# Two-layer graph network on one core: one-hots of the first layer made further ahead of the sums that are added

## The chip, the cores and the metric

The kernel runs on one core of a Trainium2 chip. The metric is the time of one execution on the device in microseconds (us). Before the change it was 2584.26 us, the median of 3 runs (2582.92 to 2584.93).

## The reference

x holds 6250 nodes with 128 features, edge_attr 206250 edges with 128 features, sorted by destination node dst; src are the source nodes. All is float32.

```python
h = relu(layernorm(x))
sums = segment_sum(edge_attr, dst); counts = segment_sum(1, dst)
x = x + softplus(concat([h, sums / max(counts, 1), global_feats[0]]) @ W.T) - log(2)
h = relu(layernorm(x))
q, k, v = h @ Wq.T, h @ Wk.T, h @ Wv.T
scores = sum(q[dst] * k[src]) / sqrt(128)
alpha = softmax of scores over the edges of each dst
x = x + relu(segment_sum(v[src] * alpha, dst) @ Wp.T + bp + h)
```

## The kernel before

**Two stages.** The first stage computes the first layer for all nodes and writes h of the second layer to a table in DRAM (`h_table`). The second stage goes over the edges again, gathers rows of that table and does the attention. Only the first stage is touched; the second starts when all of `h_table` is written (every engine waits for `h2_stored` or for work that follows from it).

**Groups and rounds.** The edges are cut into 124 groups of 128 x 13 (13 edges in each partition, 832 KB). Because dst is sorted, the edges of one group fall into a window of 56 nodes from a base that is read from `base_i`. Four groups are a round (`RING` = 4, i = 0 to 3), so there are 31 rounds, 0 to 30. For each group g, in the first stage:

- SyncE loads the edges into one of four slots of `rows` once the sums of group g-4 are done.
- VectorE makes the one-hot (`make_onehot`, L1228): for each edge a row of 56 with a one at its node, in one of four slots.
- GpSimd folds the 13 one-hots to 4 in two additions (`add_pairs`, L541 and L545); VectorE adds these up (`sum_onehot`, L1236), which gives the counts' operand.
- TensorE multiplies one-hot by edges (`sums`, L663, 13 products, 26 records) into one of two slots of PSUM tile pB.
- ScalarE copies the result to SBUF (`copy_sums1`, L911).
- TensorE turns the sums and spreads the counts (`turn_sums`, L672 and L673) into one of two slots of PSUM tile pA. It does so for group g-1 behind the sums of group g.
- VectorE adds the turned sums to `sums_norms` at the group's window (`add_sums`, L1245 and L1248). Before the change it adds group g-2 in the step that makes the one-hot of group g. The window's base is loaded into a register ahead of it (`load_base`, L378).

**Node steps.** From round 7 on (`NODE_START`), each round also has the node work of a pair of tiles p = round - 7 (2 x 125 nodes; 25 pairs): GpSimd takes the finished sums (`take_sums`, L564 and L565) and clears them (`clear_sums`, L557); ScalarE makes h1, TensorE turns it (`turn_h1`, L681) and multiplies by the weights (`project`, L690 to L695); VectorE divides by the counts and adds (`make_update`, L1283 to L1292); ScalarE computes the softplus in three operations (`softplus`, L974 to L978); GpSimd adds X (`join_x`, L551); VectorE stores the new X (`add_update`, L1296) and computes the layer-norm statistics (`statistics`, L1303 to L1318); ScalarE takes the root (`root_h2`), VectorE refines it (`scale_h2`, L1272 to L1324), ScalarE makes h2 and stores it to `h_table` (`make_h2`), TensorE turns it (`turn_h2`, L702) and multiplies it by Wqk (`query`, L707).

**What sets the order.** Each engine has one queue written out by hand: in each step i of a round the work of one group, and behind it the node steps that the code names for that i. Semaphores join the queues. An engine that waits holds back all that stands behind. The waits that matter here: `sums` of g waits for the one-hot of g; `make_onehot` of g waits for the sums of g-4 (slot); `turn_sums` of group n waits until group n-2 is added (its slot of pA); `add_sums` of n waits until n is turned; `sum_onehot` waits for `pairs_added`; `add_update` waits for `x_joined`; `project` waits for `sums_taken`.

```python
wait_if(pe, sums_added, n - lag + 1)     # turn_sums, lag = 2
wait_if(dve, sums_ready, used)           # make_onehot, used = g - RING + 1
dve.wait_ge(sums_turned, n + 1)          # add_sums
```

## Time and profile before

| | |
|---|---|
| median of 3 runs | 2584.26 us |
| the profiled execution | 2584.34 us |
| its span | 2582.5 us |
| busy shares: TensorE, VectorE, ScalarE, GpSimd | 85%, 54%, 24%, 67% |
| first stage: from the first one-hot to the start of the second stage | 30.0 to 563.9 us |

The span runs from the first to the last instruction; 1.8 us of the execution lie outside it. The times in the rows are microseconds from the start of the span. PE is TensorE, DVE VectorE, ACT ScalarE, POOL GpSimd. PEclk is the granted clock of TensorE as a share of full speed: 1.00 is 2.4 GHz, 0.50 is 1.2 GHz. In the timeline a row has start, duration, engine, line, operation, out<-in, and in brackets how long the engine was idle before it and what ended that. The tiles h1, h2, update and softp lie in the memory of `onehot`, the one-hots of the first stage in that of `work`, and so the rows name them.

### The profile page before, as it was taken

The page shows a single profiled execution, that of the slowest core. Times are in us where ns is not written, and L with a number is a line of the kernel's source. Part 1 is how long each engine was busy: PE and PEld are TensorE (multiplying, and loading weights), DVE is VectorE, ACT ScalarE, POOL GpSimd, SP SyncE. Part 2 cuts the span into 40 slices and gives each one's busy share as a digit, 9 for nine tenths or more (in the row PEclk, how much of TensorE's full clock was granted, in tenths as well). Part 3 has the DMA queues.
Part 4 walks back from the last instruction along what each step waited for, and adds up shares of the span by engine and source line. Part 5 has one row for each costly group of instructions (what it writes and reads, how often), then busy time and mean ns, then how long its engine had stood idle before and what let it go on. Part 6 is the DMA issues. An engine that isn't in the chain of part 4 may idle for free.

```text
span 2582.5 us, 50602 instructions
## 1 busy us (share of the span) xinstructions
PE 2201.3 (85%) x12445; PEld 2082.2 (81%) x12446; DVE 1382.4 (54%) x2765; ACT 632.5 (24%) x1530; POOL 1737.2 (67%) x1946
## 2 busy tenths in 40 slices
PE   1677777747988888999999999999999999999998
PEld 1566666636888888888888898988988888888888
DVE  2577777733445555555555555555555555555554
ACT  1523323322222222222222222222222222222221
POOL 3354444437777777777777777777777777777772
PEclk8898888865555555555555555555555555555555
DMA  7686556612222222222222222222222222222221
GB/s 163 222 299 215 201 200 209 215 48 55 56 55 54 55 54 54 59 59 59 60 58 58 59 58 58 59 58 58 59 59 58 59 59 57 59 59 58 59 59 29
DMA packets 140741, 227.74 MB, mean 88 GB/s; under 512 B 69644, under 2 KB 99439, under 8 KB 140607
## 3 DMA queue, kind: packets, MB, share of 16 engines
q0 software_dynamic: 50592, 103.71, 15.3%
q1 hardware_dynamic: 77629, 118.97, 14.6%
q10 hardware_dynamic: 12386, 3.73, 0.6%
q14 instruction: 106, 0.87, 0.1%
q8 instruction: 28, 0.46, 0.1%
HBM read 219.86 MB, written 6.42 MB: 88 GB/s over the span
## 4 chain that ended last, share of the span: by engine, by line
PE 37%; POOL 30%; issue 15%; DMA 8%; DVE 4%; ACT 3%; SPq 1%; ACTq 1%; DVEq 0%; POOLq 0%
POOL rows L612 30%; PE pD L825 12%; PE pA L776 8%; PE pB L799 7%; DMA rows<-h_table,srcs 6%; PE pB L663 6%; DMA X<-in_x_dram 2%; DVE work L1228 1%; DVE X L1296 1%; DMA rows<-in_edge_attr_dram 1%; PE pD L693 1%; PE pD L787 1%; POOL onehot L551 1%; PE pD L809 1%; PE pD L815 1%
## 5 line engine op out<-in xcount | busy, mean ns | idle before, releaser
L612 POOL DMA_INDIRECT rows<-h_table,srcs x1581 | 1493.5, 945 | 493.9 <-issue 485.1
L825 PEld LDWEIGHTS pD<-work,rows 128*128 128x128 f32 x3162 | 733.8, 333 | 4.9 <-DVE work L1448 1.3
L825 PE MATMUL pD<-work,rows 128*128 128x56 f32 x3162 | 718.1, 402 | 1.1 <-DVE work L1448 1.1
L1077 ACT ACTIVATE work<-pA 128x512 f32<-128x512 f32 x496 | 256.3, 517 | 1536.4 <-PE pA L776 1532.7
L776 PE MATMUL pA<-ident,rows 128*128 128x128 f32 x1581 | 455.1, 430 | 186.0 <-DMA rows<-h_table,srcs 182.3
L776 PEld LDWEIGHTS pA<-ident,rows 128*128 128x128 f32 x1581 | 313.8, 242 | 216.4 <-issue 168.4
L799 PE MATMUL pB<-QK,work 128*128 x1612 | 358.7, 418 | 0.7 <-ACT work L1077 0.7
L799 PE MATMUL pC<-QK,work 128*128 x1612 | 356.7, 420 | 0.7 <-ACT work L1077 0.7
L799 PEld LDWEIGHTS pB<-QK,work 128*128 128x128 f32 x1612 | 354.1, 333 | 1.1 <-issue 1.1
L799 PEld LDWEIGHTS pC<-QK,work 128*128 128x128 f32 x1612 | 351.3, 333 | 1.1 <-issue 1.1
L663 PE MATMUL pB<-rows,work 128*64 128x128 f32 x3224 | 259.4, 311 | 104.6 <-DVE work L1228 93.6
L663 PEld LDWEIGHTS pB<-rows,work 128*64 128x64 f32 x3224 | 225.1, 157 | 126.5 <-DVE work L1228 82.3
L541 POOL TENSOR_TENSOR work<-work 128x336 f32<-128x336 f32 x124 | 111.0, 895 | 209.0 <-DVE work L1228 205.2
L1418 DVE TENSOR_REDUCE tile_top<-work 128x56 f32<-128x728 f32 x124 | 184.0, 1484 | 4.2
L1452 DVE TENSOR_REDUCE pA<-work 128x56 f32<-128x728 f32 x124 | 184.0, 1484 | 4.2
L1468 DVE TENSOR_TENSOR sums_norms<-sums_norms,pD 128x56 f32 x124 | 26.5, 213 | 262.3 <-PE pD L825 258.1
L1415 DVE TENSOR_TENSOR work<-pC,work 128x728 f32<-128x728 f32 x62 | 56.8, 916 | 168.4 <-PE pC L799 168.4
L1415 DVE TENSOR_TENSOR work<-pB,work 128x728 f32<-128x728 f32 x62 | 56.8, 916 | 163.4 <-PE pB L799 163.4
L1228 DVE TENSOR_TENSOR work<-pC,dst_w 128x728 f32<-128x728 f32 x124 | 113.4, 916 | 8.6 <-issue 5.0
L1425 DVE TENSOR_REDUCE group_top<-pD 56x1 f32<-56x128 f32 x124 | 34.5, 278 | 146.7 <-PE pD L809 144.6
L1406 DVE TENSOR_TENSOR onehot<-pA,dst_w 128x728 f32<-128x728 f32 x124 | 112.2, 905 | 0.0
L1438 DVE TENSOR_TENSOR work<-work,pA 128x728 f32<-128x728 f32 x124 | 112.1, 904 | 0.0
(155 smaller groups left out, 1735.8 us busy)
## 6 DMA issues: line engine op xcount, KB each, us to landing
rows<-in_edge_attr_dram SPq DMA_DIRECT2D x124, 832.0 KB, 5.0
work<-h_table SPq DMA_DIRECT2D x3008, 0.5 KB
rows<-h_table,srcs POOLq DMA_INDIRECT x1581
work<-h_table ACTq DMA_DIRECT2D x960, 0.5 KB
X<-in_x_dram SPq DMA_DIRECT2D x1, 3125.0 KB
h_table<-onehot ACTq DMA_DIRECT2D x25, 125.0 KB
work<-h_table SPq DMA_DIRECT2D x25, 125.0 KB
out_dram<-work SPq DMA_DIRECT2D x25, 125.0 KB
```

The costliest lines, as they stand in the source:

```text
L612: pool.indirect_dma_start(out=rows[:, slot, j, :], out_offset=None, in_=h_table, in_offset=bass.IndirectOffsetOnAxis(ap=srcs[:, slot, j:j ...
L663: mm = pe.matmul(pB[half:half + WS, slot, 0:P], onehot32[:, edge_slot, j, :], rows[:, edge_slot, j, :], start=(j < 2), stop=(j >= J - 2))
L776: mm = pe.transpose(pA[:, 0, a * P:(a + 1) * P], row_tile(rows_slot, half, j), ident[:, :])
L799: mm = pe.matmul(scores_ps[slot][:, j, :], rowsT[:, j, :], QK[:, bass.ds(base, W)], start=True, stop=True)
L825: mm = pe.matmul(agg_ps, row_tile(rows_slot, half, j), probs[:, j, :], start=(j == 0), stop=(j == J - 1))
L1077: act.activation(rowsT[:, a:b, :], pA[:, 0, 0:(b - a) * P].rearrange("p (j e) -> p j e", e=P), ACT.Copy).then_inc(rowsT_ready, 1)
L1228: dve.tensor_tensor(onehot32[:, slot, :, 0:W], iota1_ps.unsqueeze(1).to_broadcast(shape), cols.unsqueeze(2).to_broadcast(shape), ALU.is_eq ...
L1406: dve.tensor_tensor(onehot[:, slot], over_tiles(iota_ps), over_window(cols), ALU.is_equal).then_inc(hot_ready, 1)
L1415: dve.tensor_tensor(masked, scores_ps[slot], unmask, ALU.add).then_inc(masked_ready, 1)
L1418: dve.tensor_reduce(tile_top[:, :], masked.rearrange("p j n -> p n j"), AX.X, ALU.max) \
L1438: dve.tensor_tensor(centred, masked, over_tiles(new_top), ALU.subtract) \
L1452: dve.tensor_reduce(prob_sum, probs.rearrange("p j n -> p n j"), AX.X, ALU.add) \
```

## The change

Four queues are reordered; no operation is added or taken away.

- VectorE: `add_sums` adds group g-4 instead of g-2 in the step of group g. `make_update` of pair p-1 moves from the end of the round before (i = 3) to i = 1; `scale_h2` of pair p-2 stands at i = 2 (before: p-1 at i = 3); `add_update` and `statistics` of p-1 move from i = 1 to i = 3.
- GpSimd: `join_x` and `take_sums` move to i = 3, the latter behind the pair sums.
- TensorE: `turn_h2` of p-2 moves behind `project` (i = 2), `query` becomes that of pair p-3, at i = 0.
- ScalarE: `make_h2`, `store_query`, `root_h2` and `copy_h2T` are moved to match.
- The last steps behind the loops are written out to match, on all four.

```diff
--- before.py
+++ after.py
@@ -566,12 +566,11 @@
 
             def node_round(k, p=None, follow=True):
                 for i in range(RING):
-                    if i == 1 and p is not None and follow:
+                    if i == 3 and p is not None and follow:
                         join_x(p - 1, p - 1)
-                    if i == 2 and p is not None:
-                        take_sums(p, p, (p + NODE_START) * RING)
                     add_pairs(i, k * RING + i, k * RING + (i - RING + 1))
                     if i == 3 and p is not None:
+                        take_sums(p, p, (p + NODE_START) * RING)
                         clear_sums(p, p)
 
             for g in range(RING):
@@ -583,9 +582,9 @@
             with pool.Fori(NODE_START + 1, ROUNDS) as k:
                 node_round(k, k - NODE_START)
             take_sums(PAIRS - 1, PAIRS - 1, G)
+            join_x(PAIRS - 2, PAIRS - 2)
             clear_sums(PAIRS - 1, PAIRS - 1)
-            for p in range(PAIRS - 2, PAIRS):
-                join_x(p, p)
+            join_x(PAIRS - 1, PAIRS - 1)
 
             pool.wait_ge(base_ready, 1)
             wide = load_wide(pool)
@@ -712,14 +711,14 @@
                     sums(i % 2, i, (k + 1) * 16, g, 2)
                     if not first or i > 0:
                         turn_sums((i - 1) % 2, (i - 1) % RING, g - 1, 2)
-                    if i == 0 and lag >= 2:
-                        turn_h2(p - 2)
-                    if i == 1 and lag >= 2:
-                        query(p - 2)
+                    if i == 0 and lag >= 3:
+                        query(p - 3)
                     if i == 1 and p is not None:
                         turn_h1(p)
                     if i == 2 and p is not None:
                         project(p)
+                    if i == 2 and lag >= 2:
+                        turn_h2(p - 2)
 
 
             pe.wait_ge(weight_copied, 7)
@@ -727,15 +726,16 @@
             edge_round(0, first=True)
             with pe.Fori(1, NODE_START) as k:
                 edge_round(k)
-            for p in range(3):
+            for p in range(4):
                 edge_round(p + NODE_START, p, lag=p)
-            with pe.Fori(NODE_START + 3, ROUNDS) as k:
-                edge_round(k, k - NODE_START, lag=2)
+            with pe.Fori(NODE_START + 4, ROUNDS) as k:
+                edge_round(k, k - NODE_START, lag=3)
             turn_sums((G - 1) % 2, (G - 1) % RING, G - 1, 2)
+            query(PAIRS - 4)
+            turn_h1(PAIRS - 1)
+            project(PAIRS - 1)
             turn_h2(PAIRS - 3)
             query(PAIRS - 3)
-            turn_h1(PAIRS - 1)
-            project(PAIRS - 1)
             turn_h2(PAIRS - 2)
             query(PAIRS - 2)
             turn_h2(PAIRS - 1)
@@ -1007,44 +1007,46 @@
                 act.sem_inc(h2_turn, 1)
                 act.activation(QK[:, bass.ds(p * PN, PN)], query_ps, ACT.Copy, scale=SCALE).then_inc(qk_stored, 1)
 
-            def node_round(k, p, lag=2, follow=True):
+            def node_round(k, p, lag=3):
                 copy_sums1(0, k * RING, 2)
                 if lag >= 1:
                     softplus(p - 1)
+                copy_sums1(1, k * RING + 1, 2)
+                copy_h1T(p)
+                if lag >= 3:
+                    store_query(p - 3, p - 3)
+                if lag >= 2:
+                    make_h2(p - 2, p - 2)
+                copy_sums1(0, k * RING + 2, 2)
+                make_h1(p + 1, p + 1)
+                copy_sums1(1, k * RING + 3, 2)
+                if lag >= 1:
+                    root_h2(p - 1)
                 if lag >= 2:
                     copy_h2T(p - 2)
-                copy_sums1(1, k * RING + 1, 2)
-                copy_h1T(p)
-                copy_sums1(0, k * RING + 2, 2)
-                if lag >= 2:
-                    store_query(p - 2, p - 2)
-                if lag >= 1:
-                    root_h2(p - 1)
-                copy_sums1(1, k * RING + 3, 2)
-                if lag >= 1:
-                    make_h2(p - 1, p - 1)
-                make_h1(p + 1, p + 1)
 
             with act.Fori(STATS_DONE, NODE_START) as k:
                 copy_round(k)
             act.wait_ge(weight_copied, 7)
             act.wait_ge(half_made, 1)
             make_h1(0, 0)
-            for p in range(3):
+            for p in range(4):
                 node_round(p + NODE_START, p, lag=p)
-            with act.Fori(NODE_START + 3, ROUNDS) as k:
+            with act.Fori(NODE_START + 4, ROUNDS) as k:
                 node_round(k, k - NODE_START)
+            copy_h1T(PAIRS - 1)
             softplus(PAIRS - 2)
+            store_query(PAIRS - 4, PAIRS - 4)
+            make_h2(PAIRS - 3, PAIRS - 3)
+            root_h2(PAIRS - 2)
             copy_h2T(PAIRS - 3)
-            copy_h1T(PAIRS - 1)
+            softplus(PAIRS - 1)
+            make_h2(PAIRS - 2, PAIRS - 2)
             store_query(PAIRS - 3, PAIRS - 3)
-            root_h2(PAIRS - 2)
-            make_h2(PAIRS - 2, PAIRS - 2)
-            softplus(PAIRS - 1)
+            root_h2(PAIRS - 1)
             copy_h2T(PAIRS - 2)
+            make_h2(PAIRS - 1, PAIRS - 1)
             store_query(PAIRS - 2, PAIRS - 2)
-            root_h2(PAIRS - 1)
-            make_h2(PAIRS - 1, PAIRS - 1)
             copy_h2T(PAIRS - 1)
             store_query(PAIRS - 1, PAIRS - 1)
 
@@ -1256,15 +1258,15 @@
                     make_onehot(i, group_cols(dst_w, g), g - RING + 1)
                     if not first or i >= 1:
                         sum_onehot((i - 1) % RING, g - 1, g - RING + 1)
-                    if not first or i >= 2:
-                        add_sums(i % 2, load_base(dve, g - 2), g - 2)
+                    if not first:
+                        add_sums(i % 2, load_base(dve, g - RING), g - RING)
                     if i == 1 and lag >= 1:
+                        make_update(p - 1)
+                    if i == 2 and lag >= 2:
+                        scale_h2(p - 2)
+                    if i == 3 and lag >= 1:
                         add_update(p - 1, p - 1)
                         statistics(p - 1, p - 1)
-                    if i == 3 and lag >= 1:
-                        scale_h2(p - 1)
-                    if i == 3 and p is not None:
-                        make_update(p)
 
             def newton_root(v, r, work, turn):
 
@@ -1337,13 +1339,15 @@
             dve.tensor_tensor(shift1[:, :], negmean1[:, :], rstd1[:, :], ALU.mult).then_inc(stats_ready, 1)
             with dve.Fori(STATS_DONE, NODE_START) as k:
                 edge_round(k)
-            for p in range(2):
+            for p in range(3):
                 edge_round(p + NODE_START, p=p, lag=p)
-            with dve.Fori(NODE_START + 2, ROUNDS) as k:
-                edge_round(k, p=k - NODE_START, lag=1)
+            with dve.Fori(NODE_START + 3, ROUNDS) as k:
+                edge_round(k, p=k - NODE_START, lag=2)
             sum_onehot((G - 1) % RING, G - 1, G - RING + 1)
-            for g in range(G - 2, G):
+            for g in range(G - RING, G):
                 add_sums(g % 2, load_base(dve, g), g)
+            make_update(PAIRS - 2)
+            scale_h2(PAIRS - 3)
             add_update(PAIRS - 2, PAIRS - 2)
             statistics(PAIRS - 2, PAIRS - 2)
             make_update(PAIRS - 1)
```

**VectorE, step i = 1 of a round with node work, from the addition of turned sums on.** Before:

```order
L1245 ISA [waits sums_added,sums_turned]
L1245 TENSOR_TENSOR sums_norms<-sums_norms,pA 128x2x56
L1248 TENSOR_TENSOR sums_norms<-sums_norms,pA 128x56 [waits even_added]
L1295 REGISTER_ALU
L1296 ISA [waits x_joined]
L1296 SCALAR_TENSOR_TENSOR X<-onehot 125x256
L1303 BN_STATS ln_stats<-X 125x6 [waits x1_ready]
L1303 ISA
L1303 BN_STATS ln_stats<-X 125x6
```

and with the change:

```order
L1247 ISA [waits sums_added,sums_turned]
L1247 TENSOR_TENSOR sums_norms<-sums_norms,pA 128x2x56
L1250 TENSOR_TENSOR sums_norms<-sums_norms,pA 128x56 [waits even_added]
L1284 REGISTER_ALU
L1285 TENSOR_SCALAR inverse<-pC 125x2 [waits projected]
L1287 RECIPROCAL inverse<-inverse 125x2 [waits counts_bounded]
L1290 SCALAR_TENSOR_TENSOR onehot<-pD,inverse,work 125x128 [waits counts_inverted]
L1290 SCALAR_TENSOR_TENSOR onehot<-pD,inverse,work 125x128
L1294 TENSOR_TENSOR onehot<-onehot,pD 125x256 [waits update_step]
```

Behind the second step's addition stood the wait for `x_joined` and the new X; now the wait for `projected` and the update of the pair before stand there. X and the statistics stand behind the addition of step i = 3.

**GpSimd, the loop of rounds with node work, from i = 0 on.** Before (L551 is the join, L564 and L565 take the sums):

```order
L367 REGISTER_ALU [waits onehot_ready]
L541 TENSOR_TENSOR work<-work 128x6x56 [waits hot_summed]
L545 TENSOR_TENSOR work<-work 128x3x56 [waits pairs_halved]
L549 REGISTER_ALU
L551 ISA [waits softp_ready]
L551 TENSOR_TENSOR onehot<-onehot,X 125x256
L537 REGISTER_ALU
L367 REGISTER_ALU [waits onehot_ready]
L541 TENSOR_TENSOR work<-work 128x6x56 [waits hot_summed]
L545 TENSOR_TENSOR work<-work 128x3x56 [waits pairs_halved]
L564 ISA [waits sums_added,projected]
L564 COPY work<-sums_norms 128x250
```

and with the change, from i = 2 on:

```order
L367 REGISTER_ALU [waits onehot_ready]
L541 TENSOR_TENSOR work<-work 128x6x56 [waits hot_summed]
L545 TENSOR_TENSOR work<-work 128x3x56 [waits pairs_halved]
L549 REGISTER_ALU
L551 ISA [waits softp_ready]
L551 TENSOR_TENSOR onehot<-onehot,X 125x256
L537 REGISTER_ALU
L541 TENSOR_TENSOR work<-work 128x6x56 [waits onehot_ready,hot_summed]
L545 TENSOR_TENSOR work<-work 128x3x56 [waits pairs_halved]
L564 ISA [waits sums_added,projected]
L564 COPY work<-sums_norms 128x250
L565 ISA
```

The join stood ahead of the pair sums of i = 1 and now stands ahead of those of i = 3; the taking of the sums stood ahead of those of i = 2 and now behind those of i = 3.

## Rows read from the trace of the kernel before

**Rows 1.** The profile page: the span, and section 1, busy time of each engine.

```profile
span 2582.5 us, 50602 instructions
...
PE 2201.3 (85%) x12445; PEld 2082.2 (81%) x12446; DVE 1382.4 (54%) x2765; ACT 632.5 (24%) x1530; POOL 1737.2 (67%) x1946
```

**Rows 2.** Windows by stage: first column the stretch, second its length (us).

```profile
core 0: us, PE busy (x) PEld busy (x) DVE busy (x) ACT busy (x) POOL busy (x), PEclk, DMA share, GB/s
29.97:105.03 75.06, 31.55 (x334) 26.70 (x334) 21.96 (x51) 40.55 (x224) 17.11 (x24) 0.73 0.52 171
105.03:141.11 36.08, 32.16 (x437) 27.17 (x439) 29.58 (x65) 4.16 (x15) 22.76 (x32) 0.95 0.86 323
182.29:522.19 339.90, 255.78 (x2600) 219.44 (x2600) 242.96 (x700) 102.60 (x318) 152.69 (x240) 0.84 0.60 208
522.19:563.90 41.71, 22.43 (x159) 17.11 (x158) 20.30 (x75) 14.64 (x42) 10.44 (x17) 0.66 0.11 35
563.90:2582.50 2018.60, 1823.45 (x8508) 1761.73 (x8508) 1022.83 (x1762) 456.92 (x893) 1493.48 (x1581) 0.50 0.22 57
```

**Rows 3.** Timeline of VectorE, one-hot rounds without node work: start, duration, line.

```profile
119.13 0.92 DVE L1228 TENSOR_TENSOR work<-pC,dst_w 128x728 f32<-128x728 f32 x1
...
120.90 0.92 DVE L1228 TENSOR_TENSOR work<-pC,dst_w 128x728 f32<-128x728 f32 x1
121.95 0.55 DVE L1236 TENSOR_REDUCE hot_sum<-work 128x56 bf16<-128x224 f32 x1
122.84 0.27 DVE L1245 TENSOR_TENSOR sums_norms<-sums_norms,pA 128x112 f32 x1 [0.35 <-PE pA L673]
```

**Rows 4.** The same, rounds with node work: first one-hot of rounds 10 and 30.

```profile
182.29 0.92 DVE L1228 TENSOR_TENSOR work<-pC,dst_w 128x728 f32<-128x728 f32 x1 [0.29 <-issue]
...
522.19 0.92 DVE L1228 TENSOR_TENSOR work<-pC,dst_w 128x728 f32<-128x728 f32 x1 [0.29 <-PE pB L663]
```

**Rows 5.** Timeline of VectorE in one round with node work.

```profile
289.42 0.94 DVE L1296 SCALAR_TENSOR_TENSOR X<-onehot 125x256 f32 x1 [2.36 <-POOL onehot L551]
...
292.17 0.92 DVE L1228 TENSOR_TENSOR work<-pC,dst_w 128x728 f32<-128x728 f32 x1
...
297.06 0.18 DVE L1272 TENSOR_TENSOR ln_newton<-ln_rstd 125x2 f32<-125x2 f32 x1
...
298.11 0.16 DVE L1283 TENSOR_SCALAR inverse<-pC 125x2 f32<-125x2 f32 x1
...
299.85 0.92 DVE L1228 TENSOR_TENSOR work<-pC,dst_w 128x728 f32<-128x728 f32 x1 [0.27 <-PE pB L663]
```

**Rows 6.** Timeline of TensorE in two rounds with node work.

```profile
302.57 0.20 PE L672 MATMUL pA<-hot_sum,ones 128*128 128x56 bf16 x1
...
304.73 0.20 PE L672 MATMUL pA<-hot_sum,ones 128*128 128x56 bf16 x1
...
309.26 2.01 PE L663 MATMUL pB<-rows,work 128*64 128x128 f32 x26 [3.54 <-DVE work L1228]
...
314.18 3.25 PE L663 MATMUL pB<-rows,work 128*64 128x128 f32 x26
...
518.84 0.49 PE L690 MATMUL pC<-ones,work 128*125 128x1 f32 x4
...
520.24 1.74 PE L663 MATMUL pB<-rows,work 128*64 128x128 f32 x26
```

**Rows 7.** Timeline of GpSimd: the pair sums of one group.

```profile
309.46 0.89 POOL L541 TENSOR_TENSOR work<-work 128x336 f32<-128x336 f32 x1 [1.88 <-DVE work L1228]
310.53 0.54 POOL L545 TENSOR_TENSOR work<-work 128x168 f32<-128x168 f32 x1 [0.18 <-POOL work L541]
```

**Rows 8.** Timeline of ScalarE: first and last of the three softplus operations.

```profile
302.94 0.42 ACT L974 ACTIVATE onehot<-onehot 125x256 f32<-125x256 f32 x1
...
303.83 0.51 ACT L978 ACTIVATE onehot<-onehot,half 125x256 f32<-125x256 f32 x1
```

**Rows 9.** Timeline of VectorE, the tail: the last pair's update added to X.

```profile
555.67 0.42 DVE L1296 SCALAR_TENSOR_TENSOR X<-onehot 125x256 f32<-125x256 f32 x1 [3.85 <-POOL onehot L551]
```

## The prediction

> **What bounds the kernel now.** The page gives the shares first: TensorE is busy 85% of the span, VectorE 54% [rows 1]. The windows by stage say where each number belongs [rows 2]. The second stage (563.9 to 2582.5, 2018.6 us) is TensorE's: 1823 of 2019 us busy at a granted clock of 0.50. The change doesn't touch it and it starts only when the first stage is over, so it moves as a block. The first stage has four parts: 75.1 us in which ScalarE's layer-norm sums hold everything (40.6 us busy, and before them the load of X), 36.1 us of four rounds without node work, 381 us of rounds with node work (141.1 to 522.2), and 41.7 us for the last round and the tail.
>
> The third part is where the change works. Twenty rounds lie between the first one-hots of rounds 10 and 30, 182.29 and 522.19 [rows 4]: 17.0 us a round. In that stretch no engine is full: TensorE 75%, VectorE 71%, GpSimd 45%, and the DMA engines 60% at 208 GB/s, where the rounds without node work reached 323 [rows 2]. So the rounds are bound by waits between the queues. Two rows show them. VectorE stands 2.36 us in front of the new X until GpSimd has joined it, then works 2.75 us on X and the statistics before it makes the next one-hot (289.42 to 292.17) [rows 5]. TensorE has no one-hot meanwhile and idles 3.54 us; its sums take 2.01 us behind that wait and 3.25 us a round's quarter later, against 1.74 us at 520.24 [rows 6]. The mean granted clock of the stretch is 0.84 [rows 2]: the wait costs TensorE twice, as idle time and as work at the lower level.
>
> **What each queue needs by itself.** VectorE, one group: from one-hot to one-hot 1.77 us when nothing is late (119.13 to 120.90). When the step follows with no node work between, the addition of pairs is late: its sum starts 1.05 us behind the one-hot's start and the addition another 0.89 us later (the base register's load stands between them), so the next step takes some 2.5 us [rows 3]. TensorE, one group: 2.16 us from turn to turn (302.57 to 304.73) at full clock [rows 6]. Four groups are 8.6 us on either, which is what the four rounds without node work take (36.1 / 4 = 9.0). Node work on TensorE at full clock: `project` about 1.6 us (1.40 from 518.84 to 520.24, and its first weights), and 1.2 us for the two turns and the query, an estimate: three products of the same width as the turn's pair inside those 2.16 us, some 0.4 each. That is 11.4 us a round. Node work on VectorE: X and statistics 2.75, `scale_h2` 1.05 (297.06 to 298.11), `make_update` 1.74 with the loop's branch (298.11 to 299.85) [rows 5].
>
> **The change, step by step.** Nothing is added or removed, so every term is a wait. I walk one round of the new order with t = 0 where VectorE has finished `make_update` of pair p-1 (behind i = 1).
> - VectorE: i = 2 to 1.8; `scale_h2` to 2.8; i = 3 to 4.6; X and statistics to 7.4; i = 0 to 9.2; i = 1, whose pairs are late, to 11.7; `make_update` of p to 13.4. In sum 1.77 x 3 + 2.5 + 1.05 + 2.75 + 1.74 = 13.35 us.
> - The join: softplus starts at 0.05 and is three operations of 0.4 to 0.5 us, 1.40 from the first's start to the last's end [rows 8]. GpSimd must first finish the pairs of i = 2: the one-hot ends at 0.9, GpSimd starts 0.25 later and needs 1.61 [rows 7], so 2.8; the join (0.7) ends at 3.5. VectorE asks for it at 4.6. The 2.36 us wait is gone with 1.1 us to spare; before, update and join stood too close together. If it were late, VectorE would wait at i = 3 and all behind it.
> - TensorE now waits where it did not: the turn of group n needs n-2 added, and that is now done in the step of group n+2, one ahead of TensorE's own. The turn of group i = 1 (behind the sums of i = 2) waits to 4.6, and `project` behind it for the taken sums: GpSimd has the one-hot of i = 3 at 3.7, its pairs at 5.6, the two copies at 6.4. So TensorE idles about 1.3 us, projects to 8.0, turns h2 to 8.4, sums i = 3 and turns to 10.5, i = 0 to 12.7, query 13.1. The sums of i = 1 end at 14.8, and their turn of i = 0 waits for VectorE's step at 13.35 + 1.8 = 15.2. Idle: 1.3 + 0.4 + some 0.2, all far shorter than the 3.54 us behind which the work ran at the lower level.
> - VectorE never waits for TensorE in this walk: it needs `project` at 11.7 (done 8.0), the turn of i = 2 in the step after t = 13.35 (done 10.5), and sums four groups back.
> - ScalarE has 5.1 us of work a round (102.6 / 20) [rows 2] and its copies are asked for one group late: no term. SyncE's loads wait for sums four groups back: 3.3 MB in 13.5 us is 247 GB/s, below the 323 reached. No term.
>
> To the 13.35 I add 0.1 for the start behind `x_joined`, and 0.15 for the engines' meeting in memory: the new X takes 0.94 us in the rounds, beside GpSimd's pair sums, and 0.42 in the tail, where GpSimd is idle [rows 5, 9]. **13.6 us a round.** These 0.5 us are already in the 2.75. The Trainium skill's page "SBUF — State Buffer", section "Who interferes with whom", states that a VectorE operation with both inputs in SBUF and a GpSimd operation that reads SBUF hold a shared pair of ports in turn, the second one waiting until the first ends; 0.94 against 0.42 agrees. It speaks against this change: VectorE's node operations now run with fewer pauses beside a busier GpSimd.
>
> **The rest.** The stage up to round 7 stays: ScalarE binds it, and the rounds without node work are already at the 8.6 us of both engines. The two-deep turned slots mean that behind the wait for the layer-norm roots TensorE starts one VectorE step later, under 1.5 us; I take 0 and keep 1.5 for the range. Round 7 has a projection but no update: 8.6 + 1.6, about 10. Round 8 has no `scale_h2`: 12.5. Rounds 9 to 30: 22 x 13.6 = 299.2. The tail: before, 41.7 less a round of 17.0 is 24.7 us. In the new order the update of the last but one pair is also in it (1.5 us, and its softplus and join, 2.2), but the last pair's softplus stands ahead of `make_h2` (0.9) on ScalarE and TensorE comes to it with less owed. I take 24.7, and 3 either way.
>
> Sum: 141.1 + 10 + 12.5 + 299.2 + 24.7 = 487.5, against 563.9: 76.4 us less. The profiled execution took 2584.3 (span 2582.5 and 1.8 outside), as the median of the runs, 2584.26: **2508 us**.
>
> **Rivals.**
> - *TensorE is co-bound.* If its granted clock still falls in each round, at `project`, its work stays the 12.8 us a round of the trace (255.8 / 20) [rows 2]; with 1.9 us of waits and some 0.3 more handed back by VectorE the round is 15.0: 2508 + 22 x 1.4 = 2539 us. For it: the lower level lasts over a whole group's sums once it has come. Against: the new idles are 1.3 us at most, and the rounds before node work, with idles of that kind, run at 0.95 [rows 2]. Chance 0.15.
> - *The port.* By the rule of the SBUF page the waits could grow. As a mechanism here: eleven VectorE operations a round have both inputs in SBUF. The one that meets a pair sum loses 0.52 us [rows 5, 9]; with two more such meetings a round, the round is 14.6 us and the time 2530. Chance 0.10.
> - *The lead is not real.* pA has two slots before and after; if the later addition takes from TensorE the freedom that the earlier one-hot gives it, each stall is handed through as now, and rounds stay at 17.0: 2508 + 22 x 3.4 = 2583, no change. Against: with VectorE as far ahead as it can be, TensorE can do two groups' sums without it, before one. Chance 0.05.
> - *Slower.* The new wait ahead of `project` (turn behind the step of i = 3, then pairs, then copies, 1.3 us in my walk) grows to the size of the 3.54 us behind which the clock fell, in every round. At half clock the 11.4 us of TensorE's work doubles toward 22; beyond 17.0 less 1.9 us of waits the kernel loses, that is once a third of the work runs at the low level. If all did, the round would be 21.5 and the time 2508 + 22 x 7.9 = 2682; at half, 17.1 + 1.9, 2627. Chance 0.02.
>
> **The numbers.** Forecast 0.68, port 0.10, co-bound 0.15, no change 0.05, slower 0.02. The range: below, the 0.25 us of allowances left out (5.5) and 3 from the tail, and some waits for pairs that vanish, 2494; above, the port's case and most of the co-bound one, 2542. A measurement of this kernel can tell about 0.2%, 5 us, from no change. Faster by more than that 0.93, within it 0.05, slower 0.02.
>
> **What would show it.** Rounds with node work 13.6 us apart from one-hot to one-hot; no wait of VectorE for the joined X; TensorE's longest idle in a round about 1.3 us, ahead of `project`, ended by GpSimd's copies; a granted clock above 0.95 between rounds 9 and 30; VectorE at 90% there; the second stage unchanged at 2018.6 us. The forecast is wrong if TensorE's clock stays near 0.84, if VectorE's idle turns up at another node step (the projection or the root), or if the tail grows by more than 3 us.

## The result

The changed kernel takes 2512.91 us (median of 4 runs, 2511.84 to 2514.28) against 2584.6 us before (median of 4 runs); the ratio of the means is 0.9719, 95% interval 0.9702 to 0.9736. The profiled execution took 2514.28 us. The page of the profile after, its span and section 1, beside [rows 1]:

```profile
span 2512.5 us, 50637 instructions
...
PE 2182.0 (87%) x12445; PEld 2059.4 (82%) x12446; DVE 1391.1 (55%) x2765; ACT 635.4 (25%) x1530; POOL 1738.1 (69%) x1946
```

The same work is done in a shorter span: TensorE's busy time is 19 us less, GpSimd's the same, VectorE's 9 us more. The windows by stage (columns as in [rows 2]):

```profile
core 0: us, PE busy (x) PEld busy (x) DVE busy (x) ACT busy (x) POOL busy (x), PEclk, DMA share, GB/s
174.97:454.64 279.67, 235.64 (x2608) 197.61 (x2609) 247.67 (x701) 105.77 (x320) 153.99 (x240) 0.89 0.74 251
454.64:495.03 40.39, 25.66 (x193) 18.96 (x191) 23.96 (x89) 14.76 (x44) 10.42 (x17) 0.69 0.19 65
495.03:2512.50 2017.47, 1823.13 (x8508) 1760.88 (x8508) 1025.49 (x1762) 457.47 (x893) 1493.10 (x1581) 0.50 0.23 57
```

The second stage takes 2017.5 us, before 2018.6; 68.9 of the 70.0 us of the span's gain lie ahead of it, as it now starts at 495.0 instead of 563.9. The first one-hots of rounds 10 and 30, from VectorE's timeline:

```profile
174.97 0.92 DVE L1230 TENSOR_TENSOR work<-pC,dst_w 128x728 f32<-128x728 f32 x1 [0.21 <-issue]
...
454.64 0.92 DVE L1230 TENSOR_TENSOR work<-pC,dst_w 128x728 f32<-128x728 f32 x1 [0.40 <-issue]
```

That is 279.67 / 20 = 13.98 us a round, before 17.0 [rows 4]. VectorE is busy for 247.7 of 279.7 us, 89%. One such round, from the one-hot of i = 0 to the next, with rows of its second half: VectorE's timeline (L1274 to L1326 are `scale_h2`, L1298 is the new X, then the statistics up to L1320) and beside it three rows of GpSimd, the second addition of the pair sums (L545), the join (L551) and the clearing of the sums (L557):

```profile
314.48 0.92 DVE L1230 TENSOR_TENSOR work<-pC,dst_w 128x728 f32<-128x728 f32 x1 [0.40 <-issue]
...
320.11 0.91 DVE L1230 TENSOR_TENSOR work<-pC,dst_w 128x728 f32<-128x728 f32 x1
...
321.85 0.34 DVE L1274 TENSOR_TENSOR ln_newton<-ln_rstd 125x2 f32<-125x2 f32 x1
...
322.35 0.54 POOL L545 TENSOR_TENSOR work<-work 128x168 f32<-128x168 f32 x1 [0.18 <-POOL work L541]
322.42 0.49 DVE L1278 TENSOR_SCALAR ln_newton<-ln_newton 125x2 f32<-125x2 f32 x1
322.84 0.73 POOL L551 TENSOR_TENSOR onehot<-onehot,X 125x256 f32<-125x256 f32 x1
322.94 0.65 DVE L1280 TENSOR_TENSOR ln_rstd<-ln_rstd,ln_newton 125x2 f32<-125x2 f32 x1
323.63 0.16 DVE L1326 SCALAR_TENSOR_TENSOR ln_shift<-ln_mean,ln_rstd 125x2 f32<-125x2 f32 x1
323.83 0.92 DVE L1230 TENSOR_TENSOR work<-pC,dst_w 128x728 f32<-128x728 f32 x1
...
325.56 0.56 DVE L1298 SCALAR_TENSOR_TENSOR X<-onehot 125x256 f32 x1
...
327.44 0.60 POOL L557 COPY sums_norms<-zero 128x500 f32 x1 [0.20 <-POOL work L565]
327.55 0.50 DVE L1317 SCALAR_TENSOR_TENSOR ln_var<-ln_diff,ln_var 125x2 f32<-125x2 f32 x1
...
328.65 0.92 DVE L1230 TENSOR_TENSOR work<-pC,dst_w 128x728 f32<-128x728 f32 x1 [0.40 <-issue]
```

No row has a wait for GpSimd's join; before the same X stood 2.36 us [rows 5]. VectorE's idle time in these rows is 0.40 us at the loop's branch; in the first half of the round it stands another 0.46 us ahead of the addition of i = 1, for the base's load. Three waits of VectorE in rounds 10 to 29 before the change, in total, times, longest:

```profile
DVE X L1296 <- POOL onehot L551: 36.8, 19, 2.7
DVE sums_norms L1245 <- PE pA L673: 20.9, 29, 2.3
DVE inverse L1283 <- PE pD L695: 7.5, 12, 0.9
```

None of the three is left in the same rounds after it. So of some 3.3 us of waits a round that are gone, 1.8 were for the join, 1.0 for turned sums and 0.4 for the projection.

What is longer is the small work: `scale_h2` takes 1.98 us from 321.85 to 323.83, before 1.05 [rows 5], and two of its operations on two elements a partition take 0.49 and 0.65 us. These two and L1317 each end within 0.02 us of the GpSimd operation that had started ahead of them (322.91 and 322.89, 323.59 and 323.57, 328.05 and 328.04). TensorE's timeline in two rounds (L689 is the first of the projection, L662 the sums):

```profile
299.54 0.81 PE L689 MATMUL pC<-ones,work 128*125 128x1 f32 x4 [1.28 <-POOL work L565]
...
302.61 3.25 PE L662 MATMUL pB<-rows,work 128*64 128x128 f32 x26
...
313.20 0.57 PE L689 MATMUL pC<-ones,work 128*125 128x1 f32 x4 [0.28 <-POOL work L565]
...
314.89 1.74 PE L662 MATMUL pB<-rows,work 128*64 128x128 f32 x26
```

The idle time ahead of the projection is 1.28 us and ended by GpSimd's copy, in place of 3.54 us ended by a one-hot [rows 6]. Still the sums behind it take 3.25 us; in the next round the wait is 0.28 us and the sums take 1.74. Two rounds of TensorE's windows:

```profile
core 0: us, PE busy (x), PEclk, DMA share, GB/s
300.80:314.50 13.70, 13.42 (x137) 0.79 0.67 226
342.30:356.40 14.10, 10.53 (x132) 1.00 0.93 330
```

One round runs at 0.79, another at 1.00. Of the twenty rounds five run at 1.00 and fifteen at 0.79 to 0.94; the mean is 0.89, before 0.84.

### The profile page after: what moved, and what is told of

Same layout as the page of the kernel before. It is cut to its first block, busy times and chain, and to the rows that moved or that the text cites. A ratio compares the mean times of both kernels' runs of the same rounds, so it can differ in the third digit from the quotient of the medians.

```text
span 2512.5 us, 50637 instructions
## 1 busy us (share of the span) xinstructions
PE 2182.0 (87%) x12445; PEld 2059.4 (82%) x12446; DVE 1391.1 (55%) x2765; ACT 635.4 (25%) x1530; POOL 1738.1 (69%) x1946
## 4 chain that ended last, share of the span: by engine, by line
POOL 34%; PE 28%; issue 18%; DMA 7%; DVE 7%; SPq 3%; DVEq 2%; ACT 1%; POOLq 0%; ACTq 0%
POOL rows L611 32%; PE pD L825 10%; PE pB L799 7%; PE pA L776 7%; DMA rows<-h_table,srcs 6%; DMA X<-in_x_dram 2%; DVEq L378 1%; SPq L449 1%; DVE work L1230 1%; POOL work L541 1%; PE pB L662 1%; DVE sums_norms L1247 1%; ACT onehot L931 1%; POOL work L545 1%; PE pD L809 1%
## 5 line engine op out<-in xcount | busy, mean ns | idle before, releaser
L662 PE MATMUL pB<-rows,work 128*64 128x128 f32 x3224 | 243.7, 299 | 8.2 <-DVE work L1230 4.6
L541 POOL TENSOR_TENSOR work<-work 128x336 f32<-128x336 f32 x124 | 111.0, 895 | 189.2 <-DVE work L1230 188.5
L662 PEld LDWEIGHTS pB<-rows,work 128*64 128x64 f32 x3224 | 212.3, 151 | 33.3 <-issue 24.4
```

Source lines behind the costliest of these rows:

```text
L541: pool.tensor_tensor(hot_pairs[:, slot, 0:HALF, 0:W], onehot32[:, slot, 1:1 + HALF, 0:W], onehot32[:, slot, 1 + HALF:J, 0:W], ALU.add).the ...
L662: mm = pe.matmul(pB[half:half + WS, slot, 0:P], onehot32[:, edge_slot, j, :], rows[:, edge_slot, j, :], start=(j < 2), stop=(j >= J - 2))
```

## The experiments

Each was timed together with the kernel before; the ratio of the changed kernel, 0.9719, is what its ratio is held against. "A round" is the mean of rounds 10 to 29 in the profiled execution. That one took up to 6 us more than the median of its kernel (2548.37 against 2542.04, 2511.89 against 2506.54), so the difference between the rounds of two kernels is uncertain by up to 0.3 us. Cuts in the code are marked by "..."; where the loop's order changes, the last steps behind the loops change with it.

**Only the node steps moved.**

```diff
-                    if not first:
-                        add_sums(i % 2, load_base(dve, g - RING), g - RING)
+                    if not first or i >= 2:
+                        add_sums(i % 2, load_base(dve, g - 2), g - 2)
...
```

> All node steps of the change, but VectorE adds the turned sums two groups late, as before. If the gain comes from the moved node steps alone (no wait for the joined X), rounds with node work come out near 14.0 us as in the changed kernel, and the time within 5 us of 2513. If VectorE needs the later addition to run ahead, TensorE can do only one group's sums while VectorE works on the new X and its statistics, and VectorE stands behind each projection: 1 to 2 us a round more, 15 to 16 us, 2535 to 2560 us.

2587.63 us, ratio 1.0003 (0.9993 to 1.0013): nothing is gained, and a round takes 17.15 us. Its waits, in total, times, longest, over 250 us (15 rounds):

```profile
PE pC L689 <- POOL work L565: 64.5, 15, 4.5
...
DVE sums_norms L1247 <- PE pA L672: 52.7, 15, 4.4
```

The wait for the joined X is gone, and 3.5 us a round for a turn stand in its place (52.7 / 15): the turn of i = 2 is behind the sums of i = 3, these behind the projection, and the projection behind VectorE's own step of i = 3, GpSimd's pairs and copies. My 15 to 16 us were too low: I had 1 to 2 us a round for this wait. I read VectorE's wait and TensorE's as one loop in which neither covers the other.

**Only the later addition.**

```diff
-                    if not first or i >= 2:
-                        add_sums(i % 2, load_base(dve, g - 2), g - 2)
+                    if not first:
+                        add_sums(i % 2, load_base(dve, g - RING), g - RING)
...
-                    if i == 2 and p is not None:
-                        take_sums(p, p, (p + NODE_START) * RING)
                     add_pairs(i, k * RING + i, k * RING + (i - RING + 1))
                     if i == 3 and p is not None:
+                        take_sums(p, p, (p + NODE_START) * RING)
                         clear_sums(p, p)
...
```

> The kernel before with only the later addition (four groups late); the taking of the sums goes behind the pair sums of i = 3, as it must. All other node steps stay at their old places. Theory: the later addition alone brings nothing, since make_update stands at the end of the round and now waits for a projection that itself waits for the addition of i = 3, the copies (0.8 us) and 1.6 us of products: over 3 us of wait in place of the 2.4 us for the joined X, rounds of 16.5 to 18 us, 2570 to 2605 us. Rival, the lead alone carries the gain: rounds of 14 to 15 us, 2513 to 2540 us.

2680.28 us, ratio 1.0368 (1.0347 to 1.0388), rounds of 20.3 to 23.0 us: 75 us above the top of what I had expected (2605). The waits over 250 us (12 rounds):

```profile
PE pA L671 <- DVE sums_norms L1247: 82.6, 27, 5.3
...
DVE ln_newton L1271 <- ACT ln_rstd L895: 41.0, 12, 3.6
DVE X L1295 <- POOL onehot L551: 39.3, 12, 4.5
```

VectorE waits for the root (3.4 us a round) and for the join (3.3 us), and TensorE for the addition of a group (6.9 us). The wait that I had named, of `make_update` for the projection, is 1.3 us in total, in 2 places: the loss came from other waits than the one that I had named. The trace has the root and the softplus in ScalarE's queue behind copies of sums that TensorE has not finished; that TensorE's waits come from VectorE's in turn is how I read the three. Neither half is worth anything alone.

**Three groups late.**

```diff
-                    if not first:
-                        add_sums(i % 2, load_base(dve, g - RING), g - RING)
+                    if not first or i >= 3:
+                        add_sums((i + 1) % 2, load_base(dve, g - 3), g - 3)
...
```

> The changed kernel with the addition three groups late in place of four. Theory: the bound is VectorE's own work (VectorE is 89% busy in these rounds), so it gives rounds of 14.0 us and 2513 us within 4. Rival, the fourth group of lead is needed: rounds over 14.3 us, 2520 us or more.

2542.04 us, ratio 0.983 (0.9811 to 0.985), 15.25 us a round. I had taken the bound for VectorE's own work at any lead, and that was wrong at three:

```profile
PE pC L689 <- POOL work L565: 43.6, 16, 2.9
DVE sums_norms L1247 <- PE pA L672: 26.2, 17, 2.5
```

VectorE waits 1.5 us a round for turned sums (26.2 / 17). Two, three, four groups: 17.15, 15.25, 13.98 us a round, and 3.5, 1.5 and 0 us of that wait. The lead is what lets VectorE pass the projection.

**The base loaded ahead of the one-hot, the sum last.**

```diff
+                    base = None if first else load_base(dve, g - RING)
                     make_onehot(i, group_cols(dst_w, g), g - RING + 1)
-                    if not first or i >= 1:
-                        sum_onehot((i - 1) % RING, g - 1, g - RING + 1)
                     if not first:
-                        add_sums(i % 2, load_base(dve, g - RING), g - RING)
+                        add_sums(i % 2, base, g - RING)
+                    if not first or i >= 1:
+                        sum_onehot((i - 1) % RING, g - 1, g - RING + 1)
```

> The changed kernel, but in each step VectorE adds the turned sums before it sums the one-hots' pairs, and the base is loaded ahead of the one-hot. In the changed kernel the pairs are late in the step behind a step without node work (0.2 us) and the base's load then stands bare (0.4 to 0.5 us). Theory: both go, 0.5 to 0.7 us a round with node work, 21 rounds, so 2499 to 2503 us. Rival: TensorE's turn waits for both operations anyway and takes over the bound, no change, 2513 us.

2559.03 us, ratio 0.9898 (0.9878 to 0.9918), 16.0 us a round: 56 us above what I had expected and worse than the changed kernel by 2 us a round. Two rows of VectorE:

```profile
307.99 0.54 DVE L1238 TENSOR_REDUCE hot_sum<-work 128x56 bf16<-128x224 f32 x1
308.94 0.92 DVE L1230 TENSOR_TENSOR work<-pC,dst_w 128x728 f32<-128x728 f32 x1 [0.42 <-issue]
```

The one-hot starts 0.95 us behind the start of the sum ahead of it, where 0.46 is the mean with no load between; the register's load stands there and nothing covers it. Over 250 us VectorE's one-hots waited 38.2 us in 52 places, the loop's branches among them: 2.4 us a round, against 0.4 in the changed kernel (8.2 us in 21 places). The load's place is tried by itself below.

**More work for VectorE.**

```diff
+                    if i == 2 and lag >= 2:
+                        dve.tensor_reduce(tile_top[:, :], dst_w[:, 0:W * J].rearrange("p (n j) -> p n j", j=J), AX.X, ALU.max)
```

> The changed kernel with one more VectorE operation a round, behind scale_h2: a reduction over 128x728 in SBUF, 1.48 us as the same shape takes in the second stage. Its result is not used. It stands in the 22 rounds from the third pair on. If VectorE's own work bounds these rounds, all of it shows: rounds of 15.4 to 15.5 us, 32 us more, about 2545 us. If TensorE's queue bounds them and VectorE has slack, under half of it shows: below 2530 us.

2527.37 us, ratio 0.9779 (0.9761 to 0.9797), 14.62 us a round. The added group of instructions, count, busy us and mean ns:

```profile
L1268 DVE TENSOR_REDUCE tile_top<-dst_w 128x56 f32<-128x728 f32 x17 | 15.4, 904 | 0.0
```

The reduction takes 0.90 us, not 1.48: the row I took the price from reads its 13 values at a stride, this one reads them side by side. It holds VectorE for 0.82 us from start to start (302.96 to 303.78 in its timeline), and 0.64 us of that shows in the round, 14.5 us in the time. So most of what VectorE is given to do shows. The threshold of the rival, under 2530 us, rested on the wrong price and decides nothing.

**More work for TensorE.**

```diff
-            def query(n):
+            def query(n, more=0):
                 pe.wait_ge(h2T_ready, n + 1)
+                for _ in range(more):
+                    pe.matmul(query_ps, Wqk[:, :], h2T, start=True, stop=True)
...
-                        query(p - 3)
+                        query(p - 3, more=4)
```

> The changed kernel with the query's product done five times instead of once in the 21 rounds of the loops that have it: some 1.4 us more TensorE work a round at full clock, the same result. VectorE bounds: TensorE's idle 1.3 us ahead of the projection takes it up, under 6 us more, 2513 to 2519 us. TensorE bounds: 25 to 35 us more, 2538 to 2548 us.

2513.84 us, ratio 0.9724 (0.9706 to 0.9742): not to be told from the changed kernel. The window of rounds 10 to 29 (columns as in [rows 2]):

```profile
175.35:457.15 281.80, 249.52 (x2766) 211.25 (x2765) 250.15 (x700) 106.48 (x320) 154.30 (x240) 0.96 0.75 253
```

TensorE is busy 249.5 us here and 235.6 in the changed kernel, at a clock of 0.96 in place of 0.89, and a round takes 14.09 us. More work and a better clock came together here, but what they leave is 0.7 us a round more of TensorE's time, and it costs nothing; and the changed kernel has no wait of VectorE for TensorE in these rounds. TensorE's work is not on the path, and neither is its clock.

**GpSimd's pair sums narrow.**

```diff
-                pool.tensor_tensor(hot_pairs[:, slot, 0:HALF, 0:W], onehot32[:, slot, 1:1 + HALF, 0:W],
-                                   onehot32[:, slot, 1 + HALF:J, 0:W], ALU.add).then_inc(pairs_halved, 1)
+                pool.tensor_tensor(hot_pairs[:, slot, 0:HALF, 0:1], onehot32[:, slot, 1:1 + HALF, 0:1],
+                                   onehot32[:, slot, 1 + HALF:J, 0:1], ALU.add).then_inc(pairs_halved, 1)
...
```

> The changed kernel with GpSimd's additions of one-hots cut to one of the 56 columns, so that the counts of the other columns are left out. GpSimd's pair sums then take a fraction of their 1.6 us a group. Theory: seven small VectorE operations that took 2.96 us a round beside GpSimd fall to some 1.5, and no sum waits for pairs (0.6 us): up to 2 us a round, until TensorE's 11.4 us and its waits bound at 12.3 to 12.8 us; time 2470 to 2485 us. Rival, the long operations have another cause than GpSimd: only the waits for pairs go, 13.3 us a round, about 2500 us.

This kernel leaves out the counts of 55 of the 56 columns. 2478.36 us, ratio 0.9585 (0.9567 to 0.9603), 12.49 us a round, both as expected. Groups of instructions in these rounds:

```profile
L541 POOL TENSOR_TENSOR work<-work 128x6 f32<-128x6 f32 x78 | 16.4, 210 | 139.6 <-DVE work L1230 139.6
L1298 DVE SCALAR_TENSOR_TENSOR X<-onehot 125x256 f32 x20 | 8.5, 425 | 0.0
L1278 DVE TENSOR_SCALAR ln_newton<-ln_newton 125x2 f32<-125x2 f32 x20 | 3.4, 169 | 0.7
L1280 DVE TENSOR_TENSOR ln_rstd<-ln_rstd,ln_newton 125x2 f32<-125x2 f32 x20 | 3.2, 161 | 0.7
L1276 DVE TENSOR_TENSOR ln_newton<-ln_newton,ln_var 125x2 f32<-125x2 f32 x20 | 10.0, 500 | 0.7
L1315 DVE TENSOR_TENSOR ln_diff<-ln_diff 125x2 f32<-125x2 f32 x20 | 9.0, 448 | 0.7
```

GpSimd's L541 falls from 895 to 210 ns, and VectorE's L1278 from 495 to 169 ns, L1280 from 524 to 161, L1298 from 572 to 425, with not one of them changed. Two others became longer, L1276 from 161 to 500 ns and L1315 from 161 to 448: GpSimd's join and its clearing of the sums are as wide as before and now fall beside these. Over rounds 10 to 29 eleven operations of VectorE (X, five of the statistics, the five of `scale_h2`) take 53.6 us for 71.7, 0.9 of the 1.49 us that a round is shorter. The length of the small operations is GpSimd's doing, of whichever of its operations runs beside them.

**The finished sums taken earlier.**

```diff
-                    add_pairs(i, k * RING + i, k * RING + (i - RING + 1))
                     if i == 3 and p is not None:
                         take_sums(p, p, (p + NODE_START) * RING)
+                    add_pairs(i, k * RING + i, k * RING + (i - RING + 1))
+                    if i == 3 and p is not None:
                         clear_sums(p, p)
```

> The changed kernel with the finished sums taken ahead of the pair sums of i = 3 on GpSimd, so that the projection can start some 0.7 to 1 us earlier. TensorE's wait ahead of the projection (1.0 us a round) shrinks to under 0.4 us. If VectorE bounds, no more than 5 us either way, 2508 to 2518 us; if the wait ahead of the projection bounds, 0.7 us a round, 2498 us; if its shorter idle keeps the clock up, a granted clock above 0.95 from 0.89.

2530.38 us, ratio 0.9789 (0.9771 to 0.9807): 17 us slower than the changed kernel, outside all that I had expected, and with TensorE's clock up to 0.93 in these rounds. TensorE's idle ahead of the projection shrank to 0.67 us as meant. VectorE has no wait for TensorE here either. The cost stands on VectorE, two rows of GpSimd and VectorE side by side:

```profile
308.13 0.89 POOL L541 TENSOR_TENSOR work<-work 128x336 f32<-128x336 f32 x1
308.21 0.83 DVE L1312 TENSOR_TENSOR ln_mean<-ln_stats 125x2 f32<-125x2 f32 x1
```

The mean of two elements takes 0.83 us, against 0.16, as it starts just behind the pair sum of i = 3, which the edit moved under the statistics. Over rounds 10 to 29 five operations of VectorE (this mean, one difference, its square, the last of the root's refinement, X) take 51.7 us for 35.6, 0.8 us a round; a round is 14.77 us, 0.8 more. A better clock and a shorter wait on TensorE bought nothing.

**`scale_h2` where GpSimd is idle.**

```diff
-                    if i == 2 and lag >= 2:
+                    if i == 1 and lag >= 2:
                         scale_h2(p - 2)
```

> The changed kernel with scale_h2 directly behind make_update at the end of i = 1, where GpSimd waits 2.1 us for the next one-hot, in place of the end of i = 2, where it runs its pair sums. Theory, the port: scale_h2's operations fall from 1.98 us to some 1.05 us together; the new X then meets the pair sums of i = 3 instead and loses up to 0.5 us: 0.4 to 0.9 us a round, 2493 to 2504 us. Rival, their length has nothing to do with GpSimd's pair sums or the place: no change, 2513 us within 4.

2506.54 us, ratio 0.9678 (0.9662 to 0.9694), 13.77 us a round: a gain, but 2.5 us short of the range expected. VectorE's timeline:

```profile
304.70 0.15 DVE L1274 TENSOR_TENSOR ln_newton<-ln_rstd 125x2 f32<-125x2 f32 x1
...
305.29 0.16 DVE L1280 TENSOR_TENSOR ln_rstd<-ln_rstd,ln_newton 125x2 f32<-125x2 f32 x1
305.49 0.16 DVE L1326 SCALAR_TENSOR_TENSOR ln_shift<-ln_mean,ln_rstd 125x2 f32<-125x2 f32 x1
...
308.60 0.57 DVE L1238 TENSOR_REDUCE hot_sum<-work 128x56 bf16<-128x224 f32 x1
309.50 0.27 DVE L1247 TENSOR_TENSOR sums_norms<-sums_norms,pA 128x112 f32 x1 [0.33 <-issue]
```

The five operations take 0.15 to 0.17 us each, 1.09 us from the first start to the next one-hot, where it was 1.98. But now no node work stands between the steps i = 2 and i = 3, the pairs of i = 2 are late, and the base's load behind the late sum stands bare: 0.90 us from sum to addition, where it is 0.44 with the load covered. The new X did not lose the 0.5 us that I had given it: it takes 0.43.

**The join earlier too.** On GpSimd `join_x` goes ahead of the pair sums of i = 2.

```diff
-                    if i == 3 and p is not None and follow:
+                    if i == 2 and p is not None and follow:
                         join_x(p - 1, p - 1)
```

> As the kernel with scale_h2 earlier, and GpSimd joins X ahead of the pair sums of i = 2, so that VectorE does not meet the join late. Theory: the join is then off VectorE's path for good, 0 to 0.5 us a round better than with scale_h2 alone, 2485 to 2502 us. Rival: the softplus is later than the one-hot of i = 2, so the join holds back the pair sums, and with them VectorE's sum in i = 3: 0.3 us a round worse.

2512.51 us, ratio 0.97 (0.9683 to 0.9716), 13.90 us a round: no better than without. By the medians it is 6 us slower, which is near the 0.3 us a round of the rival; the profiles have 0.13 us, and the intervals against the kernel before overlap. VectorE's sum now waits up to 1.0 us for the pair sums behind the join (9.2 us in twenty rounds), as the rival had it.

**The turned sums added first.** The load stands behind the one-hot here.

```diff
                     make_onehot(i, group_cols(dst_w, g), g - RING + 1)
-                    if not first or i >= 1:
-                        sum_onehot((i - 1) % RING, g - 1, g - RING + 1)
                     if not first:
                         add_sums(i % 2, load_base(dve, g - RING), g - RING)
+                    if not first or i >= 1:
+                        sum_onehot((i - 1) % RING, g - 1, g - RING + 1)
```

> The changed kernel with the turned sums added before the pairs are summed, and the base's load behind the one-hot (in the kernel that also put the sum last the load stood ahead of the one-hot, and VectorE waited 0.7 us for it in three steps of four). Theory: behind the one-hot the load is hidden by it, and the late pairs cost nothing: 0.3 to 0.5 us a round, 2500 to 2507 us. Rival: the load is never hidden in this order, each step grows: over 2525 us.

2502.43 us, ratio 0.966 (0.9644 to 0.9677), 13.54 us a round. With the kernel that put the load ahead of the one-hot this differs in that place alone, and by 2.5 us a round.

**Both.** `scale_h2` behind `make_update` and the turned sums added first.

> Both edits at once: scale_h2 behind make_update at i = 1, and the turned sums added before the pairs are summed. With scale_h2 earlier alone the round fell by 0.94 us of shorter operations and lost 0.7 us again to late pairs in the step of i = 3; with the addition first, late pairs cost nothing. Theory: both sums hold, rounds of 12.6 to 12.9 us, 2484 to 2491 us. Rival: TensorE's queue (11.4 us, and its wait ahead of the projection) bounds by then: 13.2 to 13.5 us, 2497 to 2503 us, no better than the addition first alone.

2492.75 us, ratio 0.963 (0.9617 to 0.9643), 13.17 us a round: the fastest of those that compute all counts, 20 us below the changed kernel, 2 us above the range expected. VectorE's timeline again (L1298 is the new X):

```profile
300.82 0.95 DVE L1298 SCALAR_TENSOR_TENSOR X<-onehot 125x256 f32 x1
...
309.21 0.15 DVE L1274 TENSOR_TENSOR ln_newton<-ln_rstd 125x2 f32<-125x2 f32 x1
...
309.99 0.16 DVE L1326 SCALAR_TENSOR_TENSOR ln_shift<-ln_mean,ln_rstd 125x2 f32<-125x2 f32 x1
```

`scale_h2` is short here as well; X now meets GpSimd's pair sum of i = 3 and takes 0.95 us instead of the 0.43 that it took with `scale_h2` moved alone, 0.5 us a round, about what the round lies above 12.6 to 12.9. The rival, TensorE's queue as the bound, had 13.2 us as well; but VectorE has no wait for TensorE in rounds 10 to 29 here. A sum of two gains has to be read for what each uncovers.

## Why the prediction was right, and where it was not

The time was forecast at 2508 and is 2512.9, inside the range; against the profiled execution (2514.3) the sum is 6.3 us short. The mechanism held; part of the nearness is luck, as the rounds are 7.8 us longer than their term and other terms gave 3.8 us back. By its steps:

- **The bound moves to VectorE's own work.** Right. TensorE took more work at no cost and VectorE took less than 0.2 us of its added 0.82 for nothing. But the walk gave four groups of lead no price, and with three the wait for turned sums is back. The rival of a lead that is not real is refuted by the same runs. The walk also counted the join's wait alone as what goes; before the change VectorE waited a further 1.4 us a round for turned sums and the projection, and these went too.
- **The join off the path.** Right: no wait in front of X. That it is enough by itself would have been wrong: with the steps moved and no lead, the ratio is 1.0003.
- **13.6 us a round.** This is the term that was mis-sized: 13.98. In the round from 314.48 to 328.65, 14.17 us, `scale_h2` takes 1.98 us for 1.05, and all the rest 12.19 for the walk's 12.30. I gave the meetings with GpSimd 0.15 us a round. By the groups of instructions of rounds 10 to 29, seven operations of VectorE (X, one difference, one variance, the four of the root's refinement) took 47.6 us before and 59.1 after, 0.58 us a round more: X became shorter (0.94 to 0.57), L1317 went from 0.16 to 0.50, L1278 and L1280 from 0.17 and 0.16 to 0.50 and 0.52. The narrow pair sums and the kernel with `scale_h2` moved show the cause. Over rounds 9 to 29 the term is 293.4 us for 285.6.
- **The port.** The rule of the Trainium skill's page "SBUF — State Buffer", section "Who interferes with whom", was given 0.10 as a rival with 1 us a round; it came to 0.58 and was the largest miss. The rule has the second operation wait until the first ends, and the trace agrees: L1280 and L1317, with two inputs, take 0.65 and 0.50 us and end within 0.02 us of GpSimd's. The pair sum of i = 3 that came under the statistics cost 17 us. The same section states that `tensor_scalar` can also come to need both ports; L1278, with one input, took 0.49 beside GpSimd and 0.17 without, which agrees, though no run here varied its operands.
- **TensorE's clock above 0.95.** Wrong: 0.89. The idle ahead of the projection is 1.28 us as forecast, and yet fifteen of the twenty rounds ran partly at 1.2 GHz. The walk had 1.9 us of idle in a round; in the window at 1.00 above it is 3.6 (14.10 less 10.53), and TensorE stands up to 1.3 us ahead of a turn as well, where I had 0.4 at most. The lower clock cost nothing that a run shows: VectorE never waits for TensorE in these rounds, and of the runs at 0.96 and 0.93 one is as fast and one slower.
- **The rest.** The start of round 7: 140.4 for 141.1. Round 7: 8.0 for 10, as VectorE has no node work in it and does not wait for the projection; nor did it with two groups of lead (8.1). Round 8: 12.9 for 12.5. The last round and the tail: 40.4 for 38.3, inside the 3 us kept. The second stage: 1.1 less. In sum 7.8 + 2.1 + 0.4 - 2.0 - 0.7 - 1.1 = 6.5, the difference up to rounding.
- **Two figures of the rivals.** For the slower one, 11.4 us doubled and 1.9 of waits are 24.7 us a round, not 21.5. For the port, ten operations a round, not eleven, have both inputs in SBUF. Neither enters the forecast.

What stays open: why the clock fell in fifteen rounds and not in the five others with the same order. With a wait of 0.67 us ahead of the projection its mean was 0.93, and no run took the wait away altogether.

## What to carry to other kernels

When two engines hand work to each other in a ring, moving a wait and giving lead are one change: each alone gained nothing here or lost 3.7%, and the two together gained 2.8%. Once the waits are gone, look at what the busier partner does beside each small operation: 0.3 to 0.7 us were lost at a time to a neighbour's operation, and placing the small ones where the neighbour waits gave 0.2 us a round at once and more with the next bare spot closed. Price the step that a move leaves uncovered, not only the one that it covers.

## What was not expected of the hardware

- A VectorE operation on 2 elements of each of 125 partitions takes 0.16 us alone and up to 0.83 us when it starts beside a GpSimd addition of 0.89 us; in the rows shown it ends within 0.02 us of GpSimd's operation.
- A register's load from memory in VectorE's queue, read behind a sum and ahead of an addition, costs some 0.45 us bare (0.90 for 0.44). Behind a one-hot of 0.92 us it costs 0.08 us on average (0.91 from the one-hot's start to the addition's, 0.83 with no load there), and ahead of the one-hot 0.5 us and more: 16.0 us a round against 13.54.
- A reduction of 128x728 takes 0.90 us with its 13 values side by side and 1.48 us with them at a stride.
